# First graph stage: equal-source sums in two halves of one PSUM bank, VectorE's mask and columns in the freed bank, filter bias as a matrix row

### What does this kernel compute?

```python
h = relu(layernorm(x)) @ W_in
Wij = ssp(f_ij @ W_f1 + b_f1) @ W_f2 + b_f2          # ssp(v) = softplus(v) - log 2; f_ij has 20 values an edge
x_ij = h[dst] * Wij * edge_weight1                   # one row of 128 for each edge
agg = segment_sum(x_ij, src, num_segments=6250)      # sums by source
x = x + ssp(agg @ W_o1 + b_o1) @ W_o2 + b_o2
# three more layers follow: attention (GAT), a graph convolution, and two weighted convolutions
```

### What was edited?

- One PSUM bank (psE) takes the equal-source sums in two halves: TensorE sums tiles 0 to 3, ScalarE copies them, TensorE sums tiles 4 to 7 into the same bank, ScalarE copies again. TensorE's order has the next filter product between the two halves.
- The other bank (psF) now holds three operands of VectorE: the triangular mask (copied once), the chunk's 8 source columns and the column of node numbers.
- The 8 compares of one tile that made S are one operation over 1024 columns.
- b_f1 is a 21st row of W_f1, against a row of ones under the attributes. ScalarE's Relu is gone; VectorE takes max(psA, 0) and adds the logarithm in one operation, which reads psA. The next product into psA waits for that sum.
- Some semaphores of the prologue are merged.

```diff
@@ -88,6 +88,7 @@
     REST = N - FULL * P
     NPAD = BLOCKS * P
     RBF = a["attr"].shape[0]
+    RB1 = RBF + 1
     NJ = BLOCKS // NODES_PER_BATCH
     BJ = NODES_PER_BATCH
     BW = BJ * P
...
@@ -152,10 +153,9 @@
         early = sb("early", 13 * D)
         W = {n: early[:, q * D:(q + 1) * D] for q, n in enumerate(("in", "f2", "o1", "o2"))}
         W.update({n: sb(f"w_{n}", D) for n in ("gat", "gc", "g0", "g1")})
-        wf1 = early[0:RBF, 4 * D:5 * D]
-        attr = [sb(f"attr{k}", CHUNK, rows=RBF)[:, :] for k in range(2)]
-        attr += [acc[0:RBF, q * CHUNK:(q + 1) * CHUNK] for q in (4, 5)]
-        bf1 = sb("bf1", 1)
+        wf1 = early[0:RB1, 4 * D:5 * D]
+        attr = [sb(f"attr{k}", CHUNK, rows=RB1)[:, :] for k in range(2)]
+        attr += [acc[0:RB1, q * CHUNK:(q + 1) * CHUNK] for q in (4, 5)]
         bo1 = sb("bo1", 1)
         rowb = {n: early[:, (5 + q) * D:(6 + q) * D] for q, n in enumerate(("bf2", "bo2", "asrc", "adst"))}
         rowb.update({n: sb(f"row_{n}", D) for n in ("gc", "b0", "b1", "slope")})
...
@@ -195,7 +195,6 @@
         iotak = sb("iotak", KEYS, F16)
         srclo = srcf
         iotak_i = big[4][:, 0:KEYS].bitcast(I32)
-        node_id = [sb(f"node_id{k}", 1) for k in range(2)]
         gather_idx = sb("gather_idx", TILES, I32)
         gather_f = sb("gather_f", TILES)
         dup = {n: sb(f"dup_{n}", TILES) for n in ("count", "is", "away", "to")}
...
@@ -229,6 +228,9 @@
         psE = pb("psE", 512)
         psF = pb("psF", 512)
         iota_ps = psB[:, 512:512 + P]
+        tri_ps = psF[:, 0:P]
+        src_ps = psF[:, P:P + TILES]
+        node_ps = psF[:, P + TILES:P + TILES + 1]
         decay_ps = psB[:, 512 + P:512 + 2 * P]
         ex_ps = psB[:, 512 + 2 * P:512 + 2 * P + TILES]
 
...
@@ -287,7 +289,8 @@
         LOADS = [(t[:, :], what) for t, what in (
             (dst_i, a["dst"]), (src_i, a["src"]), (ew, a["ew"]), (cut, a["cut"]), (W["in"], a["w_in"]), (W["f2"], a["w_f2"]),
             (W["o1"], a["w_o1"]), (W["o2"], a["w_o2"]), (W["gat"], a["w_gat"]), (W["gc"], a["w_gc"]), (W["g0"], a["w_0"]),
-            (W["g1"], a["w_1"]), (wf1, a["w_f1"]), (bf1, a["b_f1"]), (bo1, a["b_o1"]))]
+            (W["g1"], a["w_1"]), (early[0:RBF, 4 * D:5 * D], a["w_f1"]),
+            (early[RBF:RB1, 4 * D:5 * D], a["b_f1"]), (bo1, a["b_o1"]))]
         LOADS += [(rowb[n][:, :], what.to_broadcast([P, D])) for n, what in (
             ("bf2", a["b_f2"]), ("bo2", a["b_o2"]), ("asrc", a["a_src"]), ("adst", a["a_dst"]), ("gc", a["b_gc"]), ("b0", a["b_0"]),
             ("b1", a["b_1"]), ("slope", a["slope"]))]
...
@@ -757,8 +760,7 @@
             def filter_ssp(st):
                 ready(act, l0["pre"], st)
                 done_before(act, l0["ssp"], st, 1)
-                A.activation(big[2][:, :], psA[:, :], ACT.Abs, bias=bf1[:, 0:1]).then_inc(l0["abs"], 1)
-                A.activation(big[0][:, :], psA[:, :], ACT.Relu, bias=bf1[:, 0:1]).then_inc(l0["relu"], 1)
+                A.activation(big[2][:, :], psA[:, :], ACT.Abs).then_inc(l0["abs"], 1)
                 ready(act, l0["abs"], st)
                 A.activation(big[3][:, :], big[2][:, :], ACT.Exp, scale=-1.0).then_inc(l0["exp"], 1)
                 ready(act, l0["exp"], st)
...
@@ -788,9 +790,10 @@
 
             def sums_kept(st):
 
+                ready(act, l0["summed_low"], st)
+                A.copy(G[st.r][:, 0:CHUNK // 2], psE[:, :]).then_inc(l0["out_low"], 1)
                 ready(act, l0["summed"], st)
-                A.copy(G[st.r][:, 0:CHUNK // 2], psE[:, :]).then_inc(l0["out_low"], 1)
-                A.copy(G[st.r][:, CHUNK // 2:CHUNK], psF[:, :]).then_inc(l0["out"], 1)
+                A.copy(G[st.r][:, CHUNK // 2:CHUNK], psE[:, :]).then_inc(l0["out"], 1)
 
             act.wait_ge(begun, 1)
             act.preload_act_table_set("natural_log_exp_and_others")
...
@@ -936,7 +939,7 @@
 
             def filter_one(st):
                 pe.wait_ge(rows_at[st.r], 48 * (st.turn + 1))
-                done_before(pe, l0["relu"], st, 1)
+                done_before(pe, l0["ssp"], st, 1)
                 for q in range(2):
                     ins = M.matmul(psA[:, q * 512:(q + 1) * 512], wf1[:, :], attr[st.r][:, q * 512:(q + 1) * 512],
                                    start=True, stop=True)
...
@@ -973,22 +976,29 @@
                                    hihot[:, t * BLOCKS:(t + 1) * BLOCKS], start=(t == 0), stop=(t == TILES - 1))
                 ins.then_inc(l1["hist"], 1)
 
-            def equal_sources_summed(st):
+            def low_sources_summed(st):
 
                 ready(pe, l0["same"], st)
                 ready(pe, l0["msg"], st)
                 done_before(pe, l0["out"], st, 1)
-                for t in range(TILES):
-                    half_bank = (psE, psF)[t // (TILES // 2)]
-                    at = t % (TILES // 2) * D
-                    ins = M.matmul(half_bank[:, at:at + D], same[st.k][:, t * P:(t + 1) * P],
+                for t in range(TILES // 2):
+                    ins = M.matmul(psE[:, t * D:(t + 1) * D], same[st.k][:, t * P:(t + 1) * P],
+                                   msg[st.k][:, t * D:(t + 1) * D], start=True, stop=True)
+                ins.then_inc(l0["summed_low"], 1)
+
+            def high_sources_summed(st):
+
+                ready(pe, l0["out_low"], st)
+                for t in range(TILES // 2, TILES):
+                    at = (t - TILES // 2) * D
+                    ins = M.matmul(psE[:, at:at + D], same[st.k][:, t * P:(t + 1) * P],
                                    msg[st.k][:, t * D:(t + 1) * D], start=True, stop=True)
                 ins.then_inc(l0["summed"], 1)
 
             pe.wait_ge(begun, 1)
             walk(pe, general, l0["over"],
-                 [(equal_sources_summed, 2), (filter_one, 0), (filter_two, 1), (window_rows, 0)],
-                 [filter_one, filter_two, equal_sources_summed], [], 2, steps=1)
+                 [(low_sources_summed, 2), (filter_one, 0), (high_sources_summed, 2), (filter_two, 1), (window_rows, 0)],
+                 [filter_one, filter_two, low_sources_summed, high_sources_summed], [], 2, steps=1)
 
 
             def table_sums_turned(j):
...
@@ -1165,19 +1175,21 @@
             if REST:
                 V.memset(X[:, FULL * D:BLOCKS * D], 0.0).then_inc(x_tail, 1)
             V.memset(half[:, :], 0.5)
+            for k in range(ROWS):
+                V.memset(attr[k][:, :], 1.0)
             V.memset(hist[:, :], 0.0)
             V.memset(zeros, 0.0).then_inc(zeroed, 1)
             dve.wait_ge(loaded, 16 * (len(LOADS) + 1 + (REST > 0)))
             dve.wait_ge(pool_consts, 6)
             link(V.tensor_copy(dst[:, :], dst_i[:, :]))
-            dve.sem_inc(pro["dst"], 1)
+            dve.sem_inc(pro["columns"], 1)
 
             V.tensor_tensor_reduce(tmp[2][:, :], W["gat"][:, :], rowb["asrc"][:, :], 1.0, 0.0, ALU.mult, ALU.add,
                                    vcol[:, 0:1])
             link(V.tensor_tensor_reduce(tmp[3][:, :], W["gat"][:, :], rowb["adst"][:, :], 1.0, 0.0, ALU.mult, ALU.add,
                                         vcol[:, 1:2]))
             V.tensor_scalar(tmp[0][:, :], ident[:, :], vcol[:, 0:1], None, ALU.mult)
-            V.tensor_scalar(tmp[1][:, :], ident[:, :], vcol[:, 1:2], None, ALU.mult).then_inc(pro["vdiag"], 1)
+            V.tensor_scalar(tmp[1][:, :], ident[:, :], vcol[:, 1:2], None, ALU.mult).then_inc(pro["columns"], 1)
 
             link(V.tensor_reduce(mix[:, 7:8], mix[:, 0:3], AX.X, ALU.max))
             link(V.tensor_scalar(mix[:, 6:7], mix[:, 7:8], -1.0, None, ALU.mult))
...
@@ -1306,30 +1318,29 @@
             link(V.reciprocal(mix[:, 6:7], mix[:, 7:8]))
             link(V.tensor_scalar(mix[:, 0:3], mix[:, 3:6], mix[:, 6:7], None, ALU.mult))
             link(V.tensor_reduce(csum[:, :], mix[:, 0:3], AX.X, ALU.add))
-            dve.wait_ge(pro["viol_all"], 1)
+            dve.wait_ge(pro["reduced"], 1)
             V.tensor_copy(flag_i[:, :], viol[:, 1:2]).then_inc(pro["flag"], 1)
 
+            V.tensor_copy(tri_ps, tri[:, :])
             start_pass(0, "rows")
             general = dve.value_load(flag_i[0:1, 0:1], min_val=0, max_val=1)
 
 
             def filter_sum(st):
-                ready(dve, l0["relu"], st)
                 ready(dve, l0["ln"], st)
                 done_before(dve, l0["wij"], st, 1)
-                V.tensor_tensor(big[4][:, :], big[0][:, :], big[1][:, :], ALU.add).then_inc(l0["ssp"], 1)
+                V.scalar_tensor_tensor(out=big[4][:, :], in0=psA[:, :], scalar=0.0, in1=big[1][:, :], op0=ALU.max,
+                                       op1=ALU.add).then_inc(l0["ssp"], 1)
 
             def spread_window(st):
 
-                V.tensor_tensor(node_id[st.k][:, :], pidx[:, :], first[:, bass.ds(st.c, 1)],
-                                ALU.add).then_inc(l0["node_id"], 1)
+                done_before(dve, l0["spread"], st, 1)
```

(50 more changed lines are left out.)

### What did one profiled run look like?

How to read it: one execution, slowest core, us unless ns; L and a number is a source line. 1 busy time by engine, 2 the same in 40 slices (tenths; PEclk the granted TensorE clock), 3 DMA queues, 4 the chain that set the end, 5 groups by cost and what they waited for, 6 DMA issues and landing times.

```text
span 6006.1 us, 92335 instructions
## 1 busy us (share of the span) xinstructions
PE 4022.8 (67%) x23985; PEld 3429.7 (57%) x23985; DVE 3118.8 (52%) x10346; ACT 1622.4 (27%) x3427; POOL 4202.0 (70%) x3756
## 2 busy tenths in 40 slices
PE   3766666666654588888855555555577786687876
PEld 2655555555554577777744444444466665576765
DVE  3655555555542788888851121113355545545455
ACT  3544444444443344444420000000211111111111
POOL 0888888888882577777737777775577774677773
PEclk8888888888877788888867777777799998899998
DMA  6655555555544222222212222221222221222221
GB/s 198 120 104 104 104 106 110 104 104 104 103 72 96 65 55 55 55 55 55 55 44 54 53 53 53 53 53 36 57 53 53 53 53 41 55 53 53 53 53 45
DMA packets 413395, 426.69 MB, mean 71 GB/s; under 512 B 142718, under 2 KB 335846, under 8 KB 413190
## 3 DMA queue, kind: packets, MB, share of 16 engines
q0 software_dynamic: 212992, 247.31, 22.5%
q1 hardware_dynamic: 200198, 177.46, 10.6%
HBM read 337.34 MB, written 87.12 MB: 71 GB/s over the span
## 4 chain that ended last, share of the span: by engine, by line
issue 25%; POOL 23%; PE 20%; DMA 12%; DVE 11%; DVEq 7%; SPq 1%; ACT 1%; POOLq 0%; ACTq 0%
POOL G L597 13%; DMA sums<-G,idx 11%; POOL sums L640 10%; PE psC L1103 7%; DVEq L435 4%; PE psA L1030 4%; PE psC L1040 3%; DVE S L1630 2%; DVE early L1619 2%; PE psE L1093 1%; DVE early L1617 1%; PE psE L1052 1%; PE psD L1045 1%; DVE acc L1653 1%; DVE dloc L1624 1%
## 5 line engine op out<-in xcount | busy, mean ns | idle before, releaser
L597 POOL DMA_INDIRECT G<-table,idx x1664 | 1571.1, 944 | 613.4 <-issue 485.8
L640 POOL DMA_INDIRECT sums<-G,idx x832 | 1429.0, 1718 | 351.8 <-issue 212.4
L615 POOL DMA_INDIRECT G<-table,idx x1248 | 1198.8, 961 | 569.3 <-issue 367.9
L953 PE MATMUL psC<-early,S 128*128 128x128 f32 x832 | 201.1, 419 | 562.3 <-ACT G L777 562.3
L953 PEld LDWEIGHTS psC<-early,S 128*128 128x128 f32 x832 | 174.7, 310 | 579.6 <-issue 579.6
L875 ACT COPY arena<-psA 128x600 f32<-128x600 f32 x208 | 136.9, 658 | 1230.6 <-PE psA L1082 1230.6
L1103 PE MATMUL psC<-arena,stage 128*128 128x192 f32 x2548 | 435.6, 334 | 2.0 <-DVE acc L1653 2.0
L1103 PEld LDWEIGHTS psC<-arena,stage 128*128 128x128 f32 x2548 | 431.8, 197 | 2.9 <-DVE acc L1653 2.9
L1082 PE MATMUL psA<-early 128*128 128x300 f32 x832 | 269.0, 448 | 217.0 <-DVE early L1619 217.0
L1630 DVE TENSOR_SCALAR S<-iota,dloc,ew 128x128 f32<-128x128 f32 x1248 | 354.9, 373 | 30.1 <-DVE dloc L1624 5.5
L1653 DVE TENSOR_TENSOR acc<-acc,psC 128x12 f32 x416 | 69.9, 168 | 576.1 <-PE psC L1103 267.5
(11 more groups left out here) (283 smaller groups left out, 9458.8 us busy)
## 6 DMA issues: line engine op xcount, KB each, us to landing
acc<-in_src_row SPq DMA_DIRECT2D x104, 512.0 KB
arena<-in_dst_row SPq DMA_DIRECT2D x104, 512.0 KB
G<-table,idx POOLq DMA_INDIRECT x2912, 2.5
sums<-G,idx POOLq DMA_INDIRECT x832
sums<-lohot SPq DMA_DIRECT2D x4, 3200.0 KB, 22.3
table<-stage SPq DMA_DIRECT2D x28, 448.0 KB, 3.0
G<-sums SPq DMA_DIRECT2D x16, 448.0 KB, 5.5
early<-table SPq DMA_DIRECT2D x104, 64.0 KB, 4.7
```

Of the source, the lines that this page charges most:

```text
L597: pool.indirect_dma_start(G[st.r][:, t * width:(t + 1) * width], None, tables[n], bass.IndirectOffsetOnAxis(ap=idx[st.r][:, t:t + 1], axis ...
L615: pool.indirect_dma_start(G[at.r][:, t * D:(t + 1) * D], None, tables[n], bass.IndirectOffsetOnAxis(ap=idx[at.r][:, t:t + 1], axis=0)).the ...
L640: pool.indirect_dma_start(sums_dram[t % SUMS], bass.IndirectOffsetOnAxis(ap=idx[st.r][:, t:t + 1], axis=0), G[st.r][:, t * D:(t + 1) * D], ...
L953: ins = M.matmul(half_bank[:, at:at + D], S[st.k][:, t * P:(t + 1) * P], h_win[st.r][:, :], start=True, stop=True)
```

### How long did it take before?

| | |
|---|---|
| median of 3 runs | 6011.06 us (6005.48 to 6014.42) |
| profiled execution, its time | 6008.26 us |
| its span | 6006.1 us |
| mean granted TensorE clock | 0.831 |
| busy in the span | PE 4022.8, PEld 3429.7, DVE 3118.8, ACT 1622.4, POOL 4202.0 us |
| busy from 400 to 1000 us | PE 388.00, PEld 328.41, DVE 319.09, ACT 264.22, POOL 503.17 us |
| busy from 1000 to 1600 us | PE 391.47, PEld 332.07, DVE 318.21, ACT 265.16, POOL 506.13 us |

### What was expected?

The prediction took GpSimd's scatter issues to bound the first stage: (1.721 - 1.54) x 832 issues = 150 us, and 6011 - 150 = 5861 us. It predicted 5862 us, between 5836 and 5915 us.

### Did it help?

The kernel now needs 2.4% less time.

The changed kernel took 5870.32 us (median of 4 runs, 5865.44 to 5874.77) against 6012.74 us (median of 4 runs, 6005.48 to 6024.85): a ratio of 0.9761, 95% interval 0.9743 to 0.9779, or 142 us less. The profiled execution has a span of 5868.2 us, 137.9 less than before.

A forecast was written before the change was run, and what follows sets the result against it.

The forecast's parts named there:

- The path: First stage: GpSimd's scatter issues bound it, 16.4 us a chunk; ScalarE, TensorE and VectorE have slack.
- The sum: GpSimd's scatters: every issue falls from 1.721 to 1.54 us, over 832 issues 150 us off the path.
- The waits between issues: GpSimd waiting for the landing of the scatter four before: 48.0 us, may grow or shrink by some 10 us.
- The slack: TensorE's turn: new order adds about 5 us, against 9.1 us of ScalarE's wait per chunk, so it should fit.
- The danger it named: Serialised halves and shared bank make a TensorE, ScalarE, VectorE loop of 17 us, giving 6073 us; chance of slower 0.03.
- The step that missed: Scatter issues run slow under VectorE operations on SBUF only; a PSUM operand in four operations brings each to 1.54 us.
- the two slow issues it had seen: Scatter issues of 2.36 and 2.63 us, said to run under the node compare and the source compare.
- The undisturbed issue: Scatter issue of 1.54 us, said to run under the message product, which has an operand in PSUM.
- the group of operations that it took: VectorE's node compare, source compare, filter sum and masked compare, all given a PSUM operand, so every issue takes 1.54 us.

### Why the prediction held, and where it missed

**The path was named rightly.** The prediction said that GpSimd's scatter issues set the first stage and that everything else has slack. They filled the stretch before (1401.9 of 1400 us) and fill it now (1250.4 of 1250 us), and the last of them starts 135.5 us earlier, of 137.9 us in the span.

**The sum was right to 4%.** The prediction said that the mean issue falls from 1.721 to 1.54 us, 150 us for 832 issues. The mean over the whole stage fell from 1718 to 1544 ns, 144.5 us. The waits between issues, allowed 10 us either way, grew by 8.9: 1.9 before the first issue, 7.0 between the others.

**The slack was enough.** The prediction said that TensorE's turn with the two halves grows by about 5 us and still fits. No row shows the 5 us. What the traces show is a wait that moved: TensorE stood 5.8 us a chunk (487.4 / 84) for ScalarE ahead of the window rows before, and stands 4.5 us (369.4 / 83) for ScalarE's copy ahead of the high half now.

```profile
PE psC L953 <- ACT G L777: 487.4, 84, 7.7
```

The line is from the waits of before, 400 to 1800 us. ScalarE's wait for the landing of the scatters fell from 9.1 to 6.5 us a chunk, and GpSimd never waited for the sums after its first issue. The danger it named, a loop longer than the 16.4 us of a chunk, didn't come: a chunk takes 1250.4 / 83 = 15.1 us.

**The step that missed is which operations hold an issue.** The prediction took any large VectorE operation that works on SBUF alone, and named the node compare and the source compare for the two slow issues it had seen. The one of 2.36 us, which it put down to the node compare, starts at 1004.75, 1.03 us ahead of that compare; what runs at its start is the filter sum:

```profile
1004.45 1.23 DVE L1320 TENSOR_TENSOR arena<-arena 128x1024 f32<-128x1024 f32 x1 [3.88 <-ACT arena L765]
```

The undisturbed issue that it compared with these, at 998.87, starts 0.47 us ahead of the message product and so says nothing of what PSUM operands do; the 17 issues that did start under the message product lost nothing. Of the 123 us lost between 400 and 1800 us, issues that started under the node compare lost 0.7; in the run with the large operations put back to SBUF (400 to 1700 us) some 78 issues started under it and lost 0.8. The filter sum cost 41.0 and the source compare 76.4 us, and what sets these two apart is that both read two tensors from SBUF. In the changed kernel with nothing but the second operand of the source compare moved back from PSUM to SBUF, the issues under that compare lost 33.0 us again, and those under no other operation did. With the source compare written as eight operations that read one SBUF tensor and a scalar column, still all in SBUF, and the filter sum reading PSUM, the old kernel with both its banks took 5854 us against 6002 us. The Trainium skill, SBUF — State Buffer, section Who interferes with whom, states that a VectorE instruction with two SBUF inputs contends with a GpSimd instruction that reads SBUF, and one with a single SBUF input outside a 2-port mode doesn't. The traces agree, with 2.63 us for an issue that starts with the source compare of two inputs and 1.54 us for one that starts with that of one. That it is the issue's reading of its row numbers that is held fits the hold at its start, but no run separated that reading from the rest of the issue.

The number came out in spite of this step, and as far as the mechanism goes that was luck: the group of operations that it took contains the ones that do hold issues, and the change gives a PSUM operand to the whole group.

**The main cause of the 142 us** is thus that VectorE's large operations no longer hold GpSimd's scatter issues by a second SBUF input: 1429.0 us of issues became 1284.5. The freed bank is one way to get there and not needed for it, as the 5854 us show.

**The parts don't add up, which the prediction didn't see.** With every large operation put back to SBUF and the new order kept, the kernel took 5911 us, so that only 41 us returned (51 by the ratios to the kernel before). Two side effects take holds away too. After an issue held by the filter sum, the next issue started 1.72 us after that operation's end, and so did the source compare, so 53 of 54 such issues were followed at once by one held again. A copy of 8 columns in between, which the change needs to fill its PSUM column, breaks that: added to the old kernel with nothing reading it, it gave 5935 us against 6012. The halves shift VectorE against the issues: alone 5981 against 6013 us, with the copy 5915 against 6012. In the changed kernel the issues take 1543 ns in the mean (400 to 1650 us), so no hold is left that the copy or the halves could take away; the 5854 us, measured with neither of the two, agree. The 150 us were the right sum because they started from the undisturbed issue and not from parts.

### What carries over to other kernels?

Where GpSimd's indirect DMAs set the pace, sort its issues by what VectorE ran at their start, and not by what ran at any time beside them; here those longer than the shortest pointed at VectorE operations with two SBUF inputs. Give such operations one SBUF input, through a PSUM operand or through a scalar column in place of a tensor, even if they take longer: 1.73 us instead of 1.21 cost nothing here. Where that isn't possible, look at the order in time: here a copy of 0.20 us that moved one such operation behind the start of an issue gave 77 us. A gain from any reordering must be tested against this before it is put down to the reordering itself.

### What did the runs show of the hardware beyond that?

- Work added to a kernel that was bound by an engine made it faster three times: 0.56 us a chunk on ScalarE by 0.9%, a VectorE copy of 0.20 us by 1.25%, and the halves, which make ScalarE and TensorE wait for each other, by 0.5%.
- The halves lower TensorE's granted clock. Stretch 400 to 1650 us of the kernel before, after, before with halves alone, and before with one SBUF input in both operations (the columns behind the busy times are the granted clock as a share of 2.4 GHz, DMA share, GB/s):

```profile
core 0: us, PE busy (x) PEld busy (x) DVE busy (x) ACT busy (x) POOL busy (x), PEclk, DMA share, GB/s
400.00:1650.00 1250.00, 810.41 (x4601) 686.40 (x4600) 662.67 (x2526) 551.12 (x1065) 1050.46 (x611) 0.81 0.59 105
```

```profile
400.00:1650.00 1250.00, 879.10 (x4978) 732.12 (x4976) 663.00 (x2245) 528.72 (x1079) 1024.55 (x664) 0.74 0.63 111
```

```profile
400.00:1650.00 1250.00, 819.78 (x4665) 682.11 (x4664) 667.17 (x2556) 569.58 (x1082) 1046.58 (x620) 0.73 0.58 106
```

```profile
400.00:1650.00 1250.00, 870.04 (x4992) 735.33 (x4992) 740.43 (x3312) 522.72 (x1087) 1041.57 (x672) 0.84 0.62 112
```

The clock is 0.81 and 0.84 without the halves and 0.74 and 0.73 with them, between the two levels of 1.2 and 2.4 GHz (0.5 and 1.0). The second filter product, which now runs behind the high half and TensorE's wait of 4.5 us for ScalarE's copy, went from 302 to 391 ns a matmul in the mean. Whether that costs time here isn't shown: GpSimd's issues, which set the pace, and the waits between them fill the stretch all the same.
